# A decoder layer: six buffers of weights, 17-column V tiles, an output projection by tiles, shifted scores

## The edit

- NE, the number of weights buffers between the exponential and the weighing, goes from 4 to 6.
- V tiles have 17 columns (16 and the ones) in place of 32, and a weighing writes 17 rows of PSUM of each group of 32.
- In batch 1 the first score product of a pair starts when its own banks are free; the wait for the second pair of banks stands behind it.
- The output projection of batch 0 is two jobs, one tile each, in units 9 and 10, ahead of their weighings, and no side job of unit 9. Its moments, centring, sum and second norm go tile by tile on VectorE. Step 15 of batch 0 is weighed in unit 7 and no longer in unit 8.
- The residual scale is multiplied into the norm's gain row once, on GpSimd, and no longer into each inverse root.
- The scaling of the down weights' second half moves from step 15 to step 6 of batch 0, the first half from step 6 to 5; the q split of batch 1's second chunk from step 4 of batch 1 to step 15 of batch 0; turning the heads of batch 0's second chunk from steps 1 to 3 to step 0; ScalarE's copy of the down weights' second half from step 5 to 7.
- Transposing x1 of batch 0 stands between the two halves of a first-stage product.

```diff
--- before.py
+++ after.py
...
 STEPS = 2 * UNITS
-NE = 4
+NE = 6
...
 HL_PAIRS = ((0, 0), (0, 1), (1, 0))
...
                 2: [(("y", 1), 7)], 3: [(("v", 1, 0), 4)], 4: [(("v", 1, 1), 5), (("x1t", 1), 6)],
                 5: [(("q", 1, 0), 4), (("v", 1, 2), 6)], 6: [(("q", 1, 1), 5)]}.get(w, [])
-    return {1: [(("delta", 0), 7)], 6: [(("x2t", 0), 2)]}.get(w, [])
+    return {6: [(("x2t", 0), 2)]}.get(w, [])
 
 
 def score_banks(b, s):
...
 def weighed_in(u):
 
+    if u in (UNITS - 1, UNITS):
+        return [2 * u - 1, 2 * u, 2 * u + 1] if u < UNITS else [2 * u]
     return [n for n in (2 * u - 1, 2 * u) if n >= 0]
 
...
         (("zt_first", 0, 0), [0]), (("zt_first", 0, 1), [7]), (("zt_first", 1, 0), [5]),
         (("zt_first", 1, 1), [6]), (("kv", 0, 0), [2]), (("kv", 0, 1), [3]), (("aq", 0), [4]), (("k", 0, 0), [1]), (("k", 0, 1), [3]),
-        (("a", 0), [7]), (("zt", 1, 0), [5]), (("zt", 1, 1), [6]), (("y", 0), [0]), (("kv", 1, 0), [2]), (("v", 0, 0), [7]), (("v", 0, 1), [4]), (("x1t", 0), [6]), (("kv", 1, 1), [0]),
+        (("a", 0), [7]), (("zt", 1, 0), [5]), (("zt", 1, 1), [6]), (("y", 0), [0]), (("kv", 1, 0), [2]), (("v", 0, 0), [7]), (("v", 0, 1), [4]), (("kv", 1, 1), [0]), (("x1t", 0), [6]),
...
         if u + 1 < B * UNITS:
             jobs += scores_of(u + 1)
+        if u - UNITS - 1 in range(TT):
+            jobs += [(("delta", 0, u - UNITS - 1), [7])]
         for n in weighed_in(u):
             jobs += pv_of(n)
...
         bo_high, bo_parts = (sb(name, [2, D], F32R) for name in ("bo_high", "bo_parts"))
-        v_sb = sb("v_sb", [P, B * KT, NH, 32])
+        v_sb = sb("v_sb", [P, B * KT, NH, HD + 1])
...
             def low(hl, raw, ready):
                 nc.gpsimd.dma_start(hl[1][:], raw, accum_op=ALU.add).then_inc(ready, 16)
+            def scale_gain():
+                pool.wait_ge(loaded["late_row"], 16)
+                pool.wait_ge(res_ready, 2)
+                nc.gpsimd.tensor_tensor(row[:, R_LG:R_LG + D], row[:, R_LG:R_LG + D],
+                                        res2[:, 0:1].to_broadcast([P, D]), ALU.mult).then_inc(lg_ready, 1)
             def x1_shifted(b):
                 pool.wait_ge(loaded["lb"], 16 * B * TT)
...
             pool.wait_ge(gate_high_ready, DC)
             low(gate_hl, gate_sb[:], gate_low_ready)
+            scale_gain()
             inverse_root(1)
             pool.wait_ge(up_high_ready, DC)
             low(up_hl, up_sb[:], up_low_ready)
             x1_shifted(1)
-            pool.wait_ge(res_ready, 2)
-            def after_cross(b):
+            def inverse_root_of(b, t):
                 uses[0] += 1
                 pool.wait_ge(var_ready, uses[0])
-                link(nc.gpsimd.tensor_tensor(rstd[:, b, :], var_eps[:, b, :], power[:, 0:TT], ALU.pow))
-                ins = nc.gpsimd.tensor_tensor(rstd_rs[:, b, :], rstd[:, b, :], res2[:, 0:1].to_broadcast([P, TT]),
-                                              ALU.mult)
-                ins.then_inc(rstd_ready, 1)
-            after_cross(0)
-            inverse_root(0)
+                nc.gpsimd.tensor_tensor(rstd[:, b, t:t + 1], var_eps[:, b, t:t + 1], power[:, 0:1],
+                                        ALU.pow).then_inc(rstd_ready, 1)
+            for t in range(TT):
+                for _ in ("cross", "second"):
+                    inverse_root_of(0, t)
             pool.wait_ge(down_negated, FC // DOWN_RUN)
             low(down_hl, down_sb[:], down_low_ready)
-            after_cross(1)
+            inverse_root(1)
             inverse_root(1)
             inverse_root(0)
...
                     if b == 1 and s == 5:
                         down_negative(0)
+                    if b == 1 and s == 7:
                         down_weights(1)
                     if b == 1 and s == STEPS - 1:
...
             def turn_heads(b, c):
                 if b > 0:
-                    dve.wait_ge(*filled("delta", b - 1))
+                    dve.wait_ge(*filled("delta", b - 1, TT - 1))
                 nc.vector.transpose(ctx_out_t[:, c, :],
                                     heads_turned[:].rearrange("p k f d -> p (k f d)")).then_inc(heads_ready[b], 1)
             def delta_moments(b):
                 dve.wait_ge(*filled("delta", b))
                 moments(b, lambda t: ps[:, bank("delta", b), D * t:D * (t + 1)], scale=res2[:, 1:2])
+            def cross_moments(t):
+                dve.wait_ge(*filled("delta", 0, t))
+                link(nc.vector.bn_stats(stats[:, 0, t, :], ps[:, bank("delta", 0, t), D * t:D * (t + 1)]))
+                link(nc.vector.bn_aggr(mean_var[:, 0, t, :], stats[:, 0, t, :]))
+                nc.vector.tensor_scalar(var_eps[:, 0, t:t + 1], mean_var[:, 0, t, 1:2], res2[:, 1:2], EPS,
+                                        ALU.mult, ALU.add).then_inc(var_ready, 1)
+                roots[0] += 1
+                root_of_tile[t] = roots[0]
+            def cross_centre(t):
+                dve.wait_ge(lg_ready, 1)
+                nc.vector.scalar_tensor_tensor(out=delta[:, t, :], in0=ps[:, bank("delta", 0, t), D * t:D * (t + 1)],
+                                               scalar=mean_var[:, 0, t, 0:1], in1=row[:, R_LG:R_LG + D],
+                                               op0=ALU.subtract, op1=ALU.mult).then_inc(*take("delta", 0, t))
+            def cross_sum(t):
+                dve.wait_ge(*taken("delta", 0, t))
+                dve.wait_ge(rstd_ready, root_of_tile[t])
+                dve.wait_ge(x1b_ready[0], 16)
+                link(nc.vector.scalar_tensor_tensor(out=delta[:, t, :], in0=delta[:, t, :], scalar=rstd[:, 0, t:t + 1],
+                                                    in1=x1b[:, t], op0=ALU.mult, op1=ALU.add))
+            def second_moments(t):
+                link(nc.vector.bn_stats(stats[:, 0, t, :], delta[:, t, :]))
+                link(nc.vector.bn_aggr(mean_var[:, 0, t, :], stats[:, 0, t, :]))
+                nc.vector.tensor_scalar(var_eps[:, 0, t:t + 1], mean_var[:, 0, t, 1:2], 1.0, EPS,
+                                        ALU.mult, ALU.add).then_inc(var_ready, 1)
+                roots[0] += 1
+                root_of_tile[t] = roots[0]
+            def second_normalise(t):
+                dve.wait_ge(rstd_ready, root_of_tile[t])
+                nc.vector.tensor_scalar(x2[:, t, :], delta[:, t, :], mean_var[:, 0, t, 0:1], rstd[:, 0, t:t + 1],
+                                        ALU.subtract, ALU.mult).then_inc(x2_ready[0], 1)
             def delta_centre(b):
+                dve.wait_ge(lg_ready, 1)
                 for t in range(TT):
                     last = nc.vector.scalar_tensor_tensor(out=delta[:, t, :], in0=ps[:, bank("delta", b), D * t:D * (t + 1)],
...
                     last = nc.vector.scalar_tensor_tensor(out=delta[:, t, :], in0=delta[:, t, :],
-                                                          scalar=rstd_rs[:, b, t:t + 1], in1=x1b[:, TT * b + t],
+                                                          scalar=rstd[:, b, t:t + 1], in1=x1b[:, TT * b + t],
                                                           op0=ALU.mult, op1=ALU.add)
                 link(last)
-            def stream2_stats(b, t):
-                nc.vector.bn_stats(stats[:, b, t, :], delta[:, t, :]).then_inc(stats_taken, 1)
-            def stream2_variance(b):
-                dve.wait_ge(stats_taken, TT)
-                for t in range(TT):
-                    last = nc.vector.bn_aggr(mean_var[:, b, t, :], stats[:, b, t, :])
-                link(last)
-                nc.vector.tensor_scalar(var_eps[:, b, :], mean_var[:, b, :, 1], 1.0, EPS,
-                                        ALU.mult, ALU.add).then_inc(var_ready, 1)
-                roots[0] += 1
-                root_of[b] = roots[0]
             def stream2_moments(b):
                 moments(b, lambda t: delta[:, t, :])
...
                     if b == 0 and s == 5:
                         take_k_low(1, 0)
+                        scale_down(0)
                     if b == 0 and s == 6:
-                        scale_down(0)
+                        scale_down(1)
                     if b == 0 and s == 7:
                         stream1_sum(1)
                     if b == 0 and s == 8:
@@ -871,29 +901,27 @@
                         split_bo()
                         v_bias(1, 2)
                     if b == 0 and s == 15:
-                        scale_down(1)
-                    if b == 1 and s == 4:
                         split_q_high(1, 1)
                         split_q_low(1, 1)
-                    if b == 1 and s == 1:
+                    if b == 1 and s == 0:
                         turn_pv(0, 1)
-                    if b == 1 and s == 2:
                         normalise_heads(0, 1)
+                        turn_heads(0, 1)
                     if b == 1 and s == 3:
-                        turn_heads(0, 1)
+                        cross_moments(0)
+                        cross_centre(0)
```

(78 more changed lines are left out.)

## The computation

```python
def xattn(hs, at, attention_mask, ...):      # B=2, S=256, T=512, D=256, NH=16, HD=16; x1 is hs
    q = proj(hs, Wq, bq); k = proj(at, Wk, bk); v = proj(at, Wv, bv)
    scores = jnp.einsum('bhsd,bhtd->bhst', q, k) / sqrt(HD)
    scores = jnp.clip(scores, -50.0, 50.0)
    scores = jnp.where(attend, scores, -10000.0)
    scores = jnp.clip(scores, -50.0, 50.0)
    probs = softmax(scores); probs = probs / (probs.sum(axis=-1, keepdims=True) + 1e-08)
    ctx = jnp.einsum('bhst,bhtd->bhsd', probs, v)
    delta = rs * (ctx @ Wo.T + bo)
    return layernorm_affine(delta)           # mean, variance + 1e-5, gamma, beta

x1 = layernorm(x + L0_attn(x))               # channel gating by the similarity of k and v
x2 = layernorm(x1 + xattn(x1, ctx_2048, mask))
x3 = layernorm(x2 + ffn(x2))                 # ffn: silu(x2 @ gate.T * gs) * (x2 @ up.T * us) @ down.T * ds
```

## Baseline

| | |
|---|---|
| median of 3 runs | 112.42 us (112.38 to 113.03) |
| the profiled execution | 112.46 us, span 110.7 us |
| granted TensorE clock, mean | 0.994 |
| PE, PEld busy | 102.3, 71.0 us |
| DVE, ACT, POOL busy | 87.6, 74.7, 26.1 us |
| exponentials (L525) | 32, 1112 ns each, 28.7 to 75.7 us; 6.0 us idle before them, 5.4 of it until scores of L1155 |

### Its profile

How to read it: one execution, slowest core, us unless ns; L and a number is a source line. 1 busy time by engine, 2 the same in 40 slices (tenths; PEclk the granted TensorE clock), 3 DMA queues, 4 the chain that set the end, 5 groups by cost and what they waited for, 6 DMA issues and landing times. The chain is left out here.

```text
span 110.7 us, 2264 instructions
## 1 busy us (share of the span) xinstructions
PE 102.3 (92%) x842; PEld 71.0 (64%) x842; DVE 87.6 (79%) x217; ACT 74.7 (67%) x112; POOL 26.1 (24%) x41
## 2 busy tenths in 40 slices
PE   6999999999999999999988998999999999999930
PEld 6846567657656665767535553533789998999820
DVE  0736995898888859889899999979979897637572
ACT  3223988968688978889879979999742352444620
POOL 7204942856252000650000003030111130200000
PEclk9999999999999999999999999999999999999997
DMA  3999999999809900089000000000077000020002
GB/s 81 280 280 334 315 418 402 302 327 232 213 7 201 178 3 6 0 157 174 6 0 0 0 6 0 0 0 6 0 145 142 6 0 0 0 95 0 6 0 95
DMA packets 8058, 12.22 MB, mean 110 GB/s; under 512 B 880, under 2 KB 5360, under 8 KB 8048
## 3 DMA queue, kind: packets, MB, share of 16 engines
q1 hardware_dynamic: 6336, 8.13, 22.4%
q0 software_dynamic: 1280, 3.80, 18.2%
q10 hardware_dynamic: 432, 0.15, 0.5%
HBM read 7.75 MB, written 0.52 MB: 75 GB/s over the span
## 5 line engine op out<-in xcount | busy, mean ns | idle before, releaser
L525 ACT ACTIVATE weights<-ps,mask_bias 128x1024 f32<-128x1024 f32 x32 | 33.9, 1112 | 6.0 <-PE ps L1155 5.4
L840 DVE TENSOR_SCALAR weights<-weights 128x1024 f32<-128x1024 f32 x32 | 21.6, 684 | 3.5 <-ACT weights L525 3.4
L1168 PE MATMUL ps<-weights,v_sb 128*32 128x256 f32 x256 | 17.8, 386 | 0.3 <-DVE weights L840 0.3
L1168 PEld LDWEIGHTS ps<-weights,v_sb 128*32 128x32 f32 x256 | 6.3, 108 | 9.8 <-DVE weights L840 3.9
L331 POOL TENSOR_TENSOR rstd<-var_eps,power 128x2 f32<-128x2 f32 x6 | 5.3, 886 | 24.1 <-DVE var_eps L603 19.5
L1155 PE MATMUL ps<-q_high,k_high 32*128 32x512 f32 x64 | 8.1, 490 | 1.5 <-ACT weights L525 0.9
L486 ACT ACTIVATE hidden_high<-silu 128x512 fp32r<-128x512 f32 x6 | 3.8, 632 | 8.3 <-DVE silu L913 6.0
L565 ACT ACTIVATE silu<-ps,col 128x256 f32<-128x256 f32 (+1 forms) x12 | 5.0, 466 | 5.8 <-PE ps L1020 5.8
L1060 PE MATMUL ps<-w_in_sb,z_t 128*128 128x512 f32 x16 | 7.9, 624 | 0.0
L1155 PEld LDWEIGHTS ps<-q_high,k_high 32*128 32x128 f32 x64 | 3.3, 181 | 7.1 <-issue 6.8
L1020 PE MATMUL ps<-x_high,gate_high 128*128 128x256 f32 x24 | 7.1, 294 | 0.2 <-issue 0.2
(11 more groups left out here) (169 smaller groups left out, 258.2 us busy)
## 6 DMA issues: line engine op xcount, KB each, us to landing
ctx_sb<-ctx_t SPq DMA_DIRECT2D x2, 512.0 KB, 7.3
w_in_sb<-w_in SPq DMA_DIRECT2D x3, 256.0 KB, 3.4
gate_sb<-gate_t SPq DMA_DIRECT2D x1, 768.0 KB, 10.7
down_sb<-down_t SPq DMA_DIRECT2D x1, 768.0 KB, 18.2
gate_low<-gate_sb POOLq DMA_DIRECT2D x1, 768.0 KB, 7.0
down_low<-down_sb POOLq DMA_DIRECT2D x1, 768.0 KB, 5.8
row<-rows SPq DMA_DIRECT2D x1, 640.0 KB, 9.3
up_sb<-up_t SPq DMA_DIRECT2D x1, 640.0 KB, 13.0
```

What stands on the lines that cost most here:

```text
L525: nc.scalar.activation(weights[:, (e - 1) % NE], ps[:, k0:k0 + 2, :].rearrange("p a (h s) -> p (a h) s", h=2), ACT.Exp, scale=SCORE_SCALE, ...
L840: nc.vector.tensor_scalar(w, w, E_HIGH, E_LOW, ALU.min, ALU.max).then_inc(clipped, 1)
L1168: last = nc.tensor.matmul(ps[32 * j:32 * (j + 1), bank("pv", b, c), S * half:S * (half + 1)], v_sb[:, b * KT + kt, (2 * c + half) * HG + j ...
```

## On the chip

The kernel now needs 0.66% less time.

| | before | after |
|---|---|---|
| median, measured side by side | 112.57 us | 111.97 us |
| ratio of the times | | 0.9934, interval 0.9914 to 0.9954 |
| span of the profiled execution | 110.7 us | 109.7 us |
| first exponential to ScalarE's first copy of x2 (the attention loops) | 28.70 to 76.78: 48.08 us | 28.44 to 75.44: 47.00 us |
| from that copy to the end of the span | 33.92 us | 34.26 us |

The kernel is faster by 0.7% of 112.57 us, about 0.74 us by the ratio. The loops gave back 1.08 us and the rest of the kernel took 0.34 us of that. The two profiled executions also differ by 0.26 us ahead of the first exponential. Ratios leave out a few executions in which the kernel ran in a slower state, while medians count every one.

A forecast was written before the change was run, and what follows sets the result against it. ScalarE's exponentials were taken to bound the loops, with a nearly unchanged tail behind the last. Terms: 112.4 - 0.6 (projection) - 0.1 (scores) + 0.1 (VectorE) = 111.8, a little more from smaller edits: 111.7 us, range 110.8 to 112.6.

The forecast's parts named there:

- within 1%: Whole kernel: measured time within 1% of the kernel before, chance 0.58; faster by over 1% 0.32, slower by over 1% 0.10.
- moving one wait: Batch 1's scores: starting the first product before the second bank pair is free returns about 0.1 of 0.15 us idle.
- the split projection: Batch 0's output projection, during batch 1's loop: in two units, with one scaling moved, ScalarE waits for neither; about 0.6 us back.
- ScalarE was read as running back to back: Batch 1's loop: exponentials of 1.11 us run without a wait, ten in 11.11 us, except around the output projection.
- a quarter: Batch 1's scores: the first quarter of each score pair starts before the second bank pair is free.
- Six buffers: Weights buffers between exponential and weighing: six only allow ScalarE more lead; no gain of their own was counted.
- 17 columns: V tiles in weighings: next to nothing, since 54 ns each was taken as the time of 256 moving columns, not the load.
- Batch 0 and the start: Batch 0's loop: side projections set the pace and stay; the reordered first-stage product moves the loop's start 0.1 us at most.
- The tail: Behind the last exponential: gate, up and down products run nearly unbroken, and the change hardly alters this stretch.
- The way to slower: Around the split projection: the second tile waits for VectorE's centring; two 0.6 us delays give 113.6 us; slower by over 1%, 0.10.

## Review

### Why the prediction was right in its time and partly wrong in its reasons

**The time.** 111.7 us was forecast, in a range of 110.8 to 112.6, with "within 1%" as the likeliest; 111.97 us was measured, by the ratio 0.66% less than before. That the total came out so close is in part luck: moving one wait was priced at 0.1 us and is worth several times that, the split projection was priced at 0.6 us and all the parts but the moved wait together brought 0.45 us in the loops, and a loss of 0.34 us behind the loops was put at nothing.

**The main cause.** The largest part of the gain, and enough for all of it, is the shift: one wait in batch 1's scores moved behind the first product. Put alone into the kernel before, it gave a ratio of 0.9925 (0.9896 to 0.9955), 0.84 us; the whole change gave 0.9934. Taken out of the changed kernel, it cost 0.43 us by the medians, and its last eight exponentials went from 8.40 to 8.91 us. The mechanism is a ring. Batch 1's scores rotate through three pairs of PSUM banks. A unit's two score steps could not start until the exponential that frees the second pair had ended (TensorE idled 0.29 us for it). From the start of that exponential it took 1.11 us to its end, 0.15 us to the scores and 1.00 us to the next unit's first exponential, so that two exponentials came every 2.26 us where without a wait two take 2.02. With the first product ahead of the wait the step of an exponential fell from 1.11 to 1.04 us in the changed kernel's last eight. With the shift alone, the profile shows 0.51 us less in the loops: 0.25 us ahead of batch 1's first exponential, 0.40 us in the next six and 0.14 us in the last ten, less 0.28 us behind the projection and behind the last exponential.

The Trainium skill's page "Perfetto Trace Analysis", section "Optimization Strategy", says that the same gap repeated on the engine that should be full can mean that there isn't enough SBUF or PSUM for the next tile. This trace agrees in part: in the last ten exponentials every pair came 0.24 us late, again and again, but the cure here was to ask for the banks one pair at a time and not to find more.

**The step that failed: ScalarE was read as running back to back.** The prediction took ten exponentials in 11.11 us as 1.11 us each with no wait. The duration of one is 1.11 us, but they overlap, and an unhindered one starts 1.01 us after the last (two in 2.12 us, eight in 8.18 us with four buffers). The row hid 0.9 us of waits. So the shift was priced at 0.1 us, from one visible wait of 0.15 us, while alone it was worth 0.8 us by the ratio (0.5 to 1.2) and 0.5 us in the loops of its profile. The visible wait itself is gone with the shift alone, where six exponentials run through; in the changed kernel ScalarE idles 0.42 us at that place, since the weighing of batch 0's last step now stands ahead of the scores. Also, what starts early is 2 of a unit's 12 score matmuls, a sixth and not a quarter.

**The second step that failed: the split projection as the main gain.** It was priced at 0.6 us, since ScalarE idled 0.68 us behind the whole projection. In the changed kernel ScalarE still idles 0.62 us around the two tiles; with the shift taken out it idles 0.37 us there. So the split does shorten this wait when scores come at the old pace, and all parts but the shift together gained 0.45 us in the loops, but 0.27 us in the time (ratio 0.9976, 0.9954 to 0.9999), since the stretch behind the loops grew by 0.38 us. Made whole again in the changed kernel, the projection cost 1.1 us, since ScalarE then idled 1.47 us; but the kernel with the shift alone, which has the projection whole and the old order of VectorE's work, was as fast as the changed one. VectorE's earlier q split and turning of the heads, with the earlier weighing of batch 0's last step, delay clips and scores, and the split wins that back. The traces show two such delays: 24 weighings, 1.49 us, ahead of scores for which ScalarE then idled 0.42 us, and with the projection whole a wait of TensorE of 0.43 us for a clip behind the turning of the heads. How much each of the three costs in the whole time stays open.

**Six buffers.** The prediction gave them no worth of their own. With four the changed kernel lost 0.30 us by the medians, within overlapping intervals, and 0.32 us in the loops, with waits of 0.75 and 0.38 us of ScalarE for a weighing. Since projection tiles now stand ahead of weighings, buffers come free later. The prediction looked only at the old order, in which no visible wait of ScalarE was for a weighing.

**17 columns.** The prediction gave them next to nothing, as the 54 ns between weighings would not depend on the load. Right: eight more weighings cost 54 ns each before and after, though a load went from 108 to 96 ns.

**Batch 0 and the start.** The prediction left batch 0's loop as it was and gave the start 0.1 us at most. The first is right in size: from the first exponential of batch 0 to the first of batch 1 the kernel before took 28.23 us and the changed one 27.86, and 0.27 of these 0.37 us came in the last unit, where batch 1's shift begins. What the reordered first-stage product is worth could not be read, since the first exponential came anywhere from 28.04 to 29.19 us in eight profiles, under code that was nearly the same up to there.

**The tail.** That the stretch behind the last exponential would hardly alter was wrong. From ScalarE's copy of x2 to the end the changed kernel took 34.26 us against 33.92, because its feed-forward products went at 12 in 1.44 us against 1.40. The edit changed nothing in these products; the dropped tile of inverse roots, with new sizes of V and weights, moved the tiles of x2 and all behind them. With 32 unused bytes put ahead of x2 the pace and the 33.92 us came back, and the kernel took 111.36 us, a ratio of 0.9901.

**The way to slower.** At 113.6 us stood a second projection tile that waits until VectorE has centred the first, with clips and scores late behind it. The wait is there, but short: TensorE's load for the second tile's bias product came 0.31 us late behind that centring, at 63.81 us, and no idle time of its matmuls is shown. The kernel with the projection whole came close to that time, at 113.21 us, with a clip late behind VectorE's other work.

The sum by parts, from the profiles: 1.08 us given back in the loops less 0.34 us in the rest is 0.74 us, as much as the ratio gives. Against the kernel with the shift alone the other parts gained 0.57 us in the loops (47.57 to 47.00) and lost 0.47 us behind them (33.79 to 34.26), so that they brought nothing that could be measured in the whole. With the 32 unused bytes, which take most of that loss away, the whole change stands at 0.9901 (0.9871 to 0.9931) against 0.9925 for the shift alone, still within overlapping intervals.

### What to carry to other kernels

Before a row of many instructions is called "back to back", divide: (time of the row - one duration) / (count - 1) against the same for the shortest row of the kind. Where an engine fills banks that another empties, wait for each bank just ahead of the first instruction that writes it, not for all at the head of a group. After an edit that adds, drops or resizes tiles, compare the pace of instructions that the edit did not touch.

### What the runs showed of the hardware

- Exponentials of 128x1024 last 1.11 us each but start 1.01 us apart where nothing is waited for: two take 2.12 us.
- The same 128x128 by 256 products in fp32r ran at 12 in 1.36, 1.40 or 1.44 us, depending on where x2 and the tiles behind it stood in SBUF, with the weights in the same place and the granted clock at full speed. The rule behind it stays open; so does whether x2's own place or a neighbour's matters, since all of them moved together.
- Weighings with 17 columns loaded in 96 ns and those with 32 in 108 ns, at the same 54 ns a step.
